# Layer 0 attention: the first unit's operands from fourfold weight columns, half projections, and another order of moves and maxima

**Trace summary.** How to read it: one execution, slowest core, us unless ns; L and a number is a source line. 1 busy time by engine, 2 the same in 40 slices (tenths; PEclk the granted TensorE clock), 3 DMA queues, 4 the chain that set the end, 5 groups by cost and what they waited for, 6 DMA issues and landing times. The chain is left out here.

```text
span 413.2 us, 7004 instructions; the slowest of 8 cores (407.4 to 413.2 us)
## 1 busy us (share of the span) xinstructions
PE 376.7 (91%) x2642; PEld 235.7 (57%) x2642; DVE 290.2 (70%) x495; ACT 218.4 (53%) x369; POOL 130.3 (32%) x112
## 2 busy tenths in 40 slices
PE   8989898999999997978899899499999999999986
PEld 8754544345445343526688677356456565565575
DVE  2657758777787882214757588439999999997863
ACT  1322241576776767474555557277465465678421
POOL 0009994000000000000366013037564574587300
PEclk9999655599999999899999899799999999999999
DMA  7675310440440000000770055604543934631010
GB/s 145 212 207 124 65 33 1 80 77 3 79 78 3 4 2 4 0 2 0 240 273 2 0 128 143 175 1 103 130 108 90 252 94 102 156 98 35 25 52 25
DMA packets 21741, 34.62 MB, mean 84 GB/s; under 512 B 5128, under 2 KB 12296, under 8 KB 21580
## 3 DMA queue, kind: packets, MB, share of 16 engines
q1 hardware_dynamic: 20908, 33.38, 32.3%
q10 hardware_dynamic: 800, 0.80, 0.8%
HBM read 14.96 MB, written 0.72 MB: 38 GB/s over the span
## 5 line engine op out<-in xcount | busy, mean ns | idle before, releaser
L603 ACT ACTIVATE a_probs<-psum 128x512 f32<-128x512 f32 (+2 forms) x160 | 80.2, 555 | 53.2 <-PE psum L670 27.8
L496 DVE TENSOR_REDUCE a_part_max<-psum 128x2 f32<-128x1024 f32 (+2 forms) x80 | 86.4, 1114 | 18.4 <-PE psum L670 9.6
L1277 ACT ACTIVATE arena<-psum 128x896 f32<-128x896 f32 (+4 forms) x48 | 38.9, 811 | 47.5 <-PE psum L1546 46.9
L1243 POOL TENSOR_TENSOR arena<-arena,keep_sb 128x128 f32<-128x128 f32 x64 | 51.2, 817 | 30.6 <-ACT arena L1299 30.6
L1367 DVE TENSOR_TENSOR arena<-arena 128x896 f32<-128x896 f32 (+6 forms) x52 | 48.2, 928 | 3.5 <-PE psum L1567 1.2
L662 PE MATMUL psum<-a_q,a_k 50*128 50x512 f32 (+3 forms) x192 | 43.7, 466 | 5.7 <-ACT a_probs L603 5.3
L752 PE MATMUL psum<-a_probs,a_values 128*17 128x512 f32 (+3 forms) x384 | 44.7, 540 | 1.4 <-ACT a_out_sb L615 1.1
L662 PE MATMUL psum<-a_k,a_q 48*128 48x512 f32 (+3 forms) x192 | 42.4, 473 | 1.9 <-DVEq L515 0.8
L1919 POOL CAST keys_hh<-arena 112x1024 fp32r<-112x1024 f32 x1 | 1.0, 1037 | 135.2 <-DMA arena<-key_aux 135.2
L662 PEld LDWEIGHTS psum<-a_q,a_k 50*128 50x128 f32 x192 | 19.6, 201 | 42.2 <-ACT a_probs L603 39.1
L1545 PE MATMUL psum<-queries,keys_hh 128*128 128x512 f32 (+4 forms) x96 | 37.0, 391 | 6.7 <-DMA queries<-a_q_low 6.0
(11 more groups left out here) (191 smaller groups left out, 690.1 us busy)
## 6 DMA issues: line engine op xcount, KB each, us to landing
keys_hh<-a_k_high SPq DMA_DIRECT2D x26, 128.0 KB, 2.3
queries<-a_q_high SPq DMA_DIRECT2D x26, 128.0 KB, 2.4
a_raw<-w SPq DMA_DIRECT2D x3, 768.0 KB, 10.0
arena<-wq SPq DMA_DIRECT2D x1, 2048.0 KB, 12.6
a_wo<-wo SPq DMA_DIRECT2D x8, 256.0 KB, 4.1
queries<-a_q_low SPq DMA_DIRECT2D x13, 128.0 KB, 2.4
keys_la<-a_k_low SPq DMA_DIRECT2D x12, 128.0 KB, 2.4
rows<-x SPq DMA_DIRECT2D x4, 256.0 KB, 8.0
```

The costliest lines, as they stand in the source:

```text
L496: nc.vector.reduce_max(part_max[:, u % 2, s, :, pair:pair + per, qb], scores, AXIS.X).then_inc(free, 1)
L603: nc.scalar.activation(to[:, pair:pair + per, par, :], ring_bank(step, per * (512 - q0)).rearrange("k (b n) -> k b n", b=per), ACT.Exp, sc ...
L1243: nc.gpsimd.tensor_tensor(part, part, keep[:, :].unsqueeze(1).broadcast_to([P, REP, OB]), ALU.mult).then_inc(masks_done, 1)
L1277: nc.scalar.activation(to, scores, ACT.Tanh, scale=1.0 / (30.0 * HD1 ** 0.5)).then_inc(tanhs_done, 1)
```

**Timings so far.**

| what | before |
|---|---|
| time, median of 3 runs | 416.69 us (416.39 to 419.4) |
| profiled execution: its own time | 414.96 us |
| its span on the slowest core (core 5) | 413.2 us |
| spans of the eight cores | 407.4 to 413.2 us |
| mean granted clock of the cores | 0.938 to 0.958 |
| busy on core 5: TensorE / VectorE / ScalarE / GpSimd | 91% / 70% / 53% / 32% |

**Reference program.**

```python
x = L0_attn_x                                   # (2, 1024, 256)
x = x + L0_attn(layernorm(x), wq, wk, wv, wo)   # 16 heads of 16, causal, softmax
x = x + L0_ffn(layernorm(x), w1, w3, w2)        # ternary weights: clip(round(w / mean|w|), -1, 1)
x = x + L1_attn(layernorm(x), ...)              # 32 heads, 8 groups, rope, alibi, soft cap
x = x + L1_ffn(layernorm(x), ...)               # 8 low-rank experts, softly mixed

def L0_attn(x, wq, wk, wv, wo):
    q, k, v = (x @ w.T for w in (wq, wk, wv))   # split in 16 heads of 16
    scores = q @ k.T / sqrt(16)                 # -inf above the diagonal
    return (softmax(scores) @ v) @ wo.T
```

**Patch.** The first unit (quad 0, first half) no longer waits for moved rows. A third weight matrix holds, for the four heads of quad 0, each head's 16 columns four times, so that a projection (`TRIPLE`) puts out all three blocks of two heads at once, in place. ScalarE writes the rounded projection times a sign per row (+1, or -1 where the block is to be the low part), VectorE computes projection times 0/1 plus this signed part (so: high part, or high part's negative plus the whole, which is the low part). Four such projections replace one; 15 projections in all where there were 12. Each projection is issued in two halves, and maxima can be issued between the halves. The list is ordered anew: projections of quads 0 and 1 come before the values; the magnitude sums go from VectorE to ScalarE and later in time; the scale items come within the third and fourth units; the DMA queues carry moves in the order of need; the maxima rows of the first two units are put by the ScalarE queue. Filler matmuls (`busy`) can stand in more places.

```diff
-    HOP, MAX_LAG, BUSY = 200.0, 4300.0, 280.0
+    HOP, MAX_LAG, BUSY = 200.0, 5000.0, 280.0
...
-    loaded = lambda u: (12500.0, 20000.0, 37000.0, 37000.0, 55000.0)[u] if u < 5 else 0.0
+    def loaded(u, i):
+        if u == 0:
+            n = 1 if maxes[0][i][3] == 0 else 4
+            return evacuated[n] if len(evacuated) > n else None
+        return (0.0, 20500.0, 36000.0, 36000.0, 54000.0)[u] if u < 5 else 0.0
...
-            start = max(pe, evacuated[next_project - 4] if next_project >= 4 else 0.0)
-            choices.append((start, 3, "project", None))
+            start = max(pe, evacuated[next_project - 4] if next_project >= 4 and part == 0 else 0.0)
+            choices.append((start + 300.0, 3, "project", None))
...
-        if scales:
-            pending.append((max(now, 12000.0), 0, scales[0]))
+        if scales and u >= 2 and i == 0 and len(scales) > 5 - u - (u == 2):
+            pending.append((now, 0, scales[0]))
...
-        if next_project == projections and (next_couple == 0 or next_mix == len(groups)) and start - pe > BUSY + HOP:
-            order.append(("busy", int((start - pe - HOP) / BUSY)))
...
+        count = int((start - pe - HOP) / BUSY)
+        if next_project == projections and count > 0:
+            if next_mix == len(groups):
+                order.append(("busy", count, last_unit + 1))
+            elif groups[next_mix][0] < 2 and groups[next_mix][1] == 0 and (next_mix == 0 or 0 in out_at):
+                order.append(("busy", count, groups[next_mix][0]))
...
+        weights.append(raw[2][:, 0:KC * 4 * P].rearrange("p (k n) -> p k n", k=KC))
+        signed = [probs[:, 1, n, :] for n in range(QUAD)]
+        triple_of = lambda which, pair: k3[:, pair, 0:512] if which == K else q3[:, 0, pair, :]
...
-        MAXES = [max_parts(half) for half in range(HALVES)]
+        MAXES = [max_parts(half) for _, half in UNITS]
+        MAXES[0] = [(qb, 0, P * (qb + 1), pair, 1) for pair in range(2) for qb in range(4)]
...
-        PROJECTIONS = [(QK, 0, 0), (V, None, 0), (V, None, 1), (QK, 0, 1), (V, None, 2), (V, None, 3)]
-        PROJECTIONS += [(QK, quad, half) for quad in range(1, QUADS) for half in range(HALVES)]
+        PROJECTIONS = [(TRIPLE, K, 0), (TRIPLE, Q, 0), (TRIPLE, K, 1), (QK, 0, 1), (TRIPLE, Q, 1)]
+        PROJECTIONS += [(QK, 1, 0), (QK, 1, 1), (V, None, 0), (V, None, 1), (V, None, 2), (V, None, 3)]
+        PROJECTIONS += [(QK, quad, half) for quad in range(2, QUADS) for half in range(HALVES)]
...
             def _(sp):
                 for n, arrived in enumerate(x_in):
                     sp.dma_start(x[:, 2 * n:2 * n + 2, :], x_dram[:, 2 * n:2 * n + 2, :]).then_inc(arrived, 16)
-                    if n in (1, 3):
-                        sp.dma_start(weights[n // 2], weights_dram[n // 2]).then_inc(weight_in[n // 2], 16)
+                    if n == 1:
+                        sp.dma_start(signs_of[:, :], tables_dram[3]).then_inc(signs_in, 16)
+                        sp.dma_start(weights[2], weights_dram[2]).then_inc(weight_in[2], 16)
+                for n in range(2):
+                    sp.dma_start(weights[n], weights_dram[n]).then_inc(weight_in[n], 16)
...
+                load_raw(0)
+                load_raw(1)
+                for part in range(2):
+                    move(sp, 0, (1,), Q, part)
+                move_quad(1, Q)
+                move_quad(1, K)
                 sp.wait_ge(ones_set, 1)
+                sp.wait_ge(low_done, tripled(1))
...
+                load_raw(2)
+                move_quad(2, Q)
+                move_quad(2, K)
                 sp.dma_start(wo_sb, wo0).then_inc(wo_in, 16)
-                move_quad(1, Q)
-                put_max(sp, 0, (1,))
-                move_quad(1, K)
-                for u in range(1, NU):
+                for u in range(2, NU):
                     put_max(sp, u)
-                    if u < 5:
-                        move_quad(2 + (u - 1) // 2, (Q, K)[(u - 1) % 2])
+                    if u < 4:
+                        move_quad(3, (Q, K)[u - 2])
...
+                    if w == TRIPLE:
+                        which, pair = PROJECTIONS[n][1:]
+                        dve.wait_ge(signs_in, 16)
+                        dve.wait_ge(high_done, split_nth[n])
+                        nc.vector.scalar_tensor_tensor(triple_of(which, pair), proj_bank(n), signs_of[:, 2 + which:3 + which],
+                                                       signed[2 * pair + which], ALU.mult, ALU.add).then_inc(low_done, 1)
+                        return
...
-                    nc.vector.tensor_reduce(sums[:, n:n + 1], raw[n][:, :], axis=AXIS.X, op=ALU.add,
-                                            apply_absolute_value=True).then_inc(summed, 1)
...
+                    elif w == TRIPLE:
+                        if n == 0:
+                            act.wait_ge(signs_in, 16)
+                        nc.scalar.activation(signed[2 * at + quad].bitcast(FP32R), proj_bank(n), ACT.Copy, scale=signs_of[:, quad:quad + 1])\
+                            .then_inc(high_done, 1)
...
+                    if kind == "sum":
+                        n = rest[0]
+                        act.wait_ge(raw_in[n], 16)
+                        nc.scalar.activation(ternary[n][1], raw[n][:, :], ACT.Abs, accum_out=sums[:, n:n + 1])\
+                            .then_inc(summed, 1)
...
+                    elif kind == "item" and rest[0] == "turn" and rest[1] < 2:
+                        put_max(act, rest[1])
...
-                        if i == 0:
+                        if of == 0:
+                            pe.wait_ge(low_done, tripled(MAXES[0][i][3]))
+                        elif i == 0:
                             pe.wait_ge(moved_of(quad, half), MOVES)
...
+                    if w == TRIPLE:
+                        which, pair = quad, at
+                        if part == 0:
+                            pe.wait_ge(rows["high_ready"], 1)
+                        at = P * (2 * which + pair)
+                        last = nc.tensor.matmul(bank, weights[TRIPLE][:, k, at:at + P], xt[:, k, 0:512], start=(k == 0), stop=(k == KC - 1))
...
-                        pe.wait_ge(low_done, split_nth[NP - 2])
-                        keep_busy(4 + (NP - 2) % 4, rest[0])
+                        count, u = rest
+                        if u == 0:
+                            pe.wait_ge(low_done, split_nth[max(n for n in split_items if proj_bank_of(n) == OUT)])
+                        elif u < NU:
+                            pe.wait_ge(outs_copied, u)
+                        keep_busy(OUT if u < NU else OUT - 1, count)
```

More of the change, by code:

```diff
@@ L209, in merge @@
         start, _, kind, what = min(choices, key=lambda c: (c[0], c[1]))
-        if next_project == projections and (next_couple == 0 or next_mix == len(groups)) and start - pe > BUSY + HOP:
-            order.append(("busy", int((start - pe - HOP) / BUSY)))
         if kind == "project":
[L213 to L219, removed]
+            start -= 300.0
+        count = int((start - pe - HOP) / BUSY)
[4 more added lines that the diff above has]
+                order.append(("busy", count, groups[next_mix][0]))
+        if kind == "project":
+            order.append(("project", next_project, part))
+            pe = start + 930.0 + (1000.0 if (next_project, part) == (2, 0) else 0.0)
+            if part == 1:
+                act = max(act, pe + HOP) + 600.0
+                dve = max(dve, act + HOP) + (690.0 if next_project < 7 or next_project > 10 else 0.0)
+                evacuated.append(dve + HOP)
+                if projections - 4 <= next_project < projections - 1:
+                    order.append(("sum", next_project - projections + 4))
+                    act += 1400.0
+                next_project += 1
+            part = 1 - part
         elif kind == "couple":
@@ L248, in merge @@
             if name == "max":
-                qb, s, width, pair, per = maxes[units[u][1]][i]
+                qb, s, width, pair, per = maxes[u][i]
                 pe = start + scores_cost(per, width, s == units[u][1])
@@ L252, in merge @@
                 next_max = [u, i + 1]
-                if i + 1 == len(maxes[units[u][1]]):
+                if i + 1 == len(maxes[u]):
                     dve += 500.0
@@ L329, in layer0_attention @@
         x_in = [sem(f"x_in{n}") for n in range(TT // 2)]
-        weight_in = [sem(f"weight_in{n}") for n in range(2)]
+        weight_in = [sem(f"weight_in{n}") for n in range(3)]
         raw_in = [sem(f"raw_in{n}") for n in range(3)]
-        moved = [sem(f"moved{n}") for n in range(QUADS + 1)]
+        moved = [sem(f"moved{n}") for n in range(QUADS)]
         (ones_set, tables_in, tables_made, made, values_set, wo_in, warm, product, high_done, low_done, values_copied, ones_in,
          filled, free, neg_ready, max_copied, max_rows, scores_ready, exps_done, mixes_done, outs_copied, recip_done,
```

(122 more changed lines are left out.)

17 lines of the change are left out of this document (9 added, 8 removed).

**After the run.** Change in run time: +2.6%.

| what | before | after |
|---|---|---|
| time, median, both measured on the same chip | 418.04 us | 429.5 us |
| ratio after to before, 95% interval | | 1.026 (1.0152 to 1.0367) |
| profiled execution: its own time | 414.96 us | 429.44 us |
| its span on the slowest core | 413.2 us (core 5) | 427.6 us (core 0) |
| spans of the eight cores | 407.4 to 413.2 us | 413.4 to 427.6 us |

The change is slower, by 1.5 to 3.7%. From the end of the last mix to the end of the span both kernels take about the same (413.2 - 187.4 = 225.8 us, 427.6 - 202.9 = 224.7 us), so the loss is made in layer 0 attention. The profiled execution after is one in which one die is slower than the other (medians of its cores 426.0 and 418.3 us); four others, with even dies, take 425.4 to 430.8 us and spread over their cores as widely (411.1 to 429.0 us).

A forecast was written before the change was run, and what follows sets the result against it. It took TensorE to set the pace where the change acts. With nothing lost at the start, 5 to 8 us won from the low clock and about 1 us of idle gave 416.7 - 7 = 409.7 us, range 402 to 418.

The forecast's parts named there:

- 3 added projections: TensorE ahead of the exponent scores: the change adds three projections at 1.9 us each, 5.7 us of work.
- The start of the exponent scores: First exponent scores, at 49.96 us before: claimed to hardly move, 48 to 51 us, with the second unit's maxima done.
- removed waits: TensorE ahead of the scores: scale wait of 1.8 us, about 3 us of filler, some 2 us of gaps removed.
- TensorE was to set the pace: Where the change acts: TensorE sets the pace, one or two of its ten microseconds idle up to 90 us.
- VectorE to have more room: Where the change acts: VectorE has more room than TensorE, and the magnitude sums are taken off it.
- idle time of one or two in ten us: TensorE's idle time as the prediction read it, in each ten-microsecond stretch up to 90 us.
- the stretch of maxima alone: First two units: second-unit maxima spread among projections, so scores, exponents and mixes follow without maxima alone between them.
- the low clock's 15 us: From 50 to 80 us at clock 0.50, about 15 us of full-clock work: a third to half won, 5 to 8 us.
- The other side: Low stretch only moves, projections outweigh returned waits, ones rows queue late, scores slip 3 us: 420 us; over 1% slower 0.16.

**Why the prediction was wrong.**

The main cause of the measured loss is one late transfer, with TensorE's low clock behind the gap that it leaves. The change keeps the fourfold weight columns in the buffer of the third ternary weight and issues the load of that weight behind the moves of the second quad: at 53.5 us, landing at 63.4 us. ScalarE waits 5.02 us for it with the last projection's evacuation behind, TensorE idles 4.04 us ahead of the first exponent scores, and on six of eight cores the granted clock then stays at the lower level for 24 to 31 us in spite of a busy TensorE. With nothing but that load (and the rows of ones) put earlier in the queue the time is 418.2 us in place of 429.5, ratio to the kernel before 0.9969 (0.9902 to 1.0037).

In two terms, on the slowest cores: the exponents start 16.3 us later than before (66.24 against 49.96 us), and from there to the end of the mixes it takes as long as before (136.7 against 137.4 us). With the load early the start is 11.0 us later and the rest 9.6 us shorter (127.8 us).

Point by point:

- *The prediction counted 3 added projections at 1.9 us, 5.7 us in all.* Their duration was right (3.67 us for two). Their price was not that: computing three projections twice cost 1.3 us in the kernel before (-0.2 to 2.9) and about 2.4 us in the kernel with the early load, which is within the noise of the two. Leaving 5.6 us of them out of the changed kernel gained nothing (430.4 us).
- *The start of the exponent scores was to hardly move, 48 to 51 us.* This is the step that failed. It came at 66.24 us. It was a sum of TensorE work and removed waits, and did not ask when the last evacuation ahead of the scores can run. Of the 16.3 us, 5.3 are the wait for the load (60.92 us with the early load). The other 11.0 are there without it, and they aren't the added projections either: with the early load and 5.6 us of projections left out the start is at 59.9 to 61.5 us, with 5.6 us more at 60.4 to 62.2 us, and with neither at 60.6 to 61.8 us.
- *TensorE was to set the pace and VectorE to have more room.* Ahead of the exponents this didn't hold: with 5.6 us of projections left out, VectorE was busy for 11.95 of the 12 us from 50 to 62 us on core 6, and TensorE for 10.12. (The idle time of one or two in ten us that the prediction read for every stretch was 0.11 us from 50 to 60 us.) Maxima of the second unit which in the kernel before ran between the exponent scores (ten pairs of matmuls from 50.70 to 65.23 us on core 5) now all stand ahead of them, and VectorE takes 1.2 us for each reduction over 1024 columns (4.76 us for four). This order is the likely source of most of the 11.0 us; no run puts it back. New gaps of TensorE add to it: 1.78 us for the fourth fourfold projection's way through ScalarE and VectorE, 2.58 us for VectorE's maxima.
- *The exponent phase was to run without the stretch of maxima alone, and to win a third to a half of the low clock's 15 us.* In the changed kernel this did not come: from 62 to 95 us the clock is 0.55 on the slowest core (0.68 before), and the phase is 0.7 us shorter. It comes once the late load is out of the way: then the same stretch is at 1.00, the granted clock is 0.963 to 0.979 over the cores where it was 0.938 to 0.958, and the phase is 9.6 us shorter.
- *The other side was named as 420 us, by a low stretch that only moves and ones rows that queue behind moves, with a slip of 3 us.* The kind of cause was right, a transfer behind moves and a low stretch that moves; but it was another transfer on the queue, the third ternary weight, and the slip 16 us. It was given a chance of 0.16. The diff shows `load_raw(2)` behind `move_quad(1, K)`, and the kernel's list puts the third "sum" ahead of the last evacuation. The queue's times in the kernel before (about 0.6 us to issue each of the 24 moves of a quad, 15 us in all, plus 10 us for a load of 768 KB to land) put the landing 25 us behind the first of those moves: 60 us, by an estimate that takes that move at 35.25 us as it was here.

That idle TensorE time ahead of the exponents, and not the wait as such, brings the clock down is supported from two sides. With 15 filler matmuls in the gap and the late load unchanged, four cores with 0.23 to 0.71 us of idle time left kept the clock at 1.00 behind it, and four with 1.55 to 1.89 us lost it; the slowest core's time did not improve (430.6 us), as two of the four stayed low for about 24 us. And with the early load, but 5.6 us of projections left out so that TensorE had 1.9 us of idle time from 50 to 62 us, the clock fell again (0.65 on core 6 from 62 to 95 us) and the kernel took 424.9 us, 6.7 us more with less to do. Idle time alone doesn't decide it: with the early load and three projections doubled, two of eight cores lost the clock behind waits of 1.34 and 1.22 us, while another kept it behind 1.53 us. The Trainium skill ("TensorE: Matmul & The Clock Gate", "HAM oscillation — how this bites in real kernels") describes such a fall for a wait on a transfer, with the next tile starting at half rate; the traces here agree as to the fall (the 50x512 pair right behind the gap takes 0.80 us, 0.50 us without it). Here the clock then stayed down for 24 to 31 us on six cores while TensorE was almost without a pause.

What stays open: what the 11.0 us of the start that the early load doesn't give back are made of, and with it why the early-load kernel is only even with the kernel before although its clock is higher; and why cores with much the same gap get the clock back after 7 to 10 us or after 24 to 31.

**What to carry to other kernels.**

When a buffer is lent to something else, follow the load that comes back into it through its queue: date its issue by the issue times of what stands ahead (0.6 us each here), add the landing time, and see which engine reads it in program order and what evacuation stands behind. Ahead of a long dense phase, idle time on TensorE can cost more than its length: a wait of 5 us, with 4 us of idle TensorE, cost 11 us, and 5.6 us less work came out 6.7 us slower. Before counting an added piece of work at its duration, see whether the start it is to delay is set by that engine at all: 5.6 us of projections more or less moved it by less than 1 us. And with eight cores the time is that of the unluckiest one, so look at the clock of every core and not only at the slowest: two of eight here ran the changed kernel in 413 to 415 us.

**What the runs showed of the hardware.**

The low clock is not given back as soon as TensorE is busy again. In the changed kernel core 0 was busy for 10.00 of the 10 us from 70 to 80 us and again from 80 to 90 us, at 0.50 both times:

```profile
70.00:80.00 10.00, 10.00 (x90) 5.37 (x90) 4.25 (x6) 3.14 (x7) 9.72 (x3) 0.50 0.36 76
80.00:90.00 10.00, 10.00 (x57) 4.38 (x57) 5.94 (x9) 5.49 (x11) 0.00 (x0) 0.50 0.05 8
```

Cores that run the same program in the same execution left that state after 10 us (cores 5 and 6) or after 24 to 31 us (the others), and between cores 0 and 6 the time from the first exponent scores to the end of the mixes differs by 12.8 us.

The price of the lower level is less than its length halved where TensorE is not the only limit: between cores 0 and 6 of the changed kernel the share of the span lost to it differs by 0.068 x 427.6 - 0.025 x 413.4 = 18.7 us, and the spans by 14.2 us.
